# Another order for the first two tiles of a conditioned attention and mixture-of-experts kernel

## The edit

All of it lies ahead of tile 2.

- TensorE: the scores of tile 0 come ahead of the V projection of tile 0. Tile 0 is written out by hand: two halves of the transposed probabilities with the transposes of tile 1's conditioned rows between them, then K, Q and V of tile 1, the multiplication with V, the router rows, and the conditioning of tile 2 ahead of tile 1's scores. The small router products stand inside tile 1.
- VectorE: `shift(0)` comes ahead of `c_add(1)` and `v_spread(0)`; the language setup is moved to tile 1; the scaled bias of the output projection (`bo_rz`) is made just ahead of `shift(0)`. The scaling of Wo by `rz` goes to GpSimd, and ScalarE first copies the LoRA product of Wo out of PSUM.
- Loads: bo, bv and the token half of x for tile 0 go from ScalarE's queue to GpSimd's, behind a wait for tile 0's condition weights; the larger constants, `lora_a` and `lora_aT` go out later on ScalarE's queue; SyncE loads the condition weights and x of tiles 2 and 3 ahead of the shared weights.
- The ALiBi table arrives as bf16 pairs packed in int32, half the bytes, and the cast is gone.

```diff
         rest_loads = [
-            (ba..., a["lora_ba"]), (consts[:, EARLY:], a["consts"][:, EARLY:]),
-            (lang_i[:, :], a["lang_of"]), (lang_b[:, :], a["lang_rows"]),
-            (a_rows, a["lora_a"]), (aT..., a["lora_aT"])]
+            (ba..., a["lora_ba"]), (lang_i[:, :], a["lang_of"]), (lang_b[:, :], a["lang_rows"])]
+        late_loads = [
+            (consts[:, EARLY:], a["consts"][:, EARLY:]), (a_rows, a["lora_a"]), (aT..., a["lora_aT"])]
...
# SyncE
-            load_tile(1, True)
+            load_x(1, 1)
+            load_condition(1, 1)
+            sp.wait_ge(c_ok, 1)
+            load_condition(2, 0)
+            sp.wait_ge(xbo_sb, 1)
+            load_x(2, 0)
             n = PROJECTIONS[3]
             sp.dma_start(wm[n]..., a["wT"][n]).then_inc(d_wT[n], 16)
             sp.dma_start(bs2_bc[:, :], a["bs2_rows"]).then_inc(d_bs2, 16)
+            load_tile(3, True)
             for j in range(NJS):
                 load_first(j, a["ws1"][j])
             load_be1(0)
-            load_tile(2, False)
-            load_tile(3, True)
...
# GpSimd
+            pool.wait_ge(d_cw[0], 32)
+            for dst, src in near_loads:
+                pool.dma_start(dst, src).then_inc(d_near, 16)
+            pool.dma_start(x_in[0][:, 0:D], a["x_both"][0, :, 0:D]).then_inc(d_first_x, 16)
...
-            pool.wait_ge(s_hot, 1)
-            nc.gpsimd.tensor_copy(lrows[...], lang_hot)
+            pool.wait_ge(s_out_low, 1)
+            nc.gpsimd.tensor_tensor(flat, flat, rz.to_broadcast([P, KC * D]), ALU.mult).then_inc(s_mrgc, 1)
...
# ScalarE
-            for dst, src in near_loads:
-                act.dma_start(dst, src).then_inc(d_near, 16)
-            act.dma_start(x_in[0][:, 0:D], a["x_both"][0, :, 0:D]).then_inc(d_first_x, 16)
...
+            act.wait_ge(s_mrg, 4)
+            copy(low_out, ps[:, 7, :]).then_inc(low_out_sb, 1)
             cT_copy(0)
             act.wait_ge(s_first, 1)
             q_copy(0)
-            tile_steps(0, between=routers_copy)
+            for dst, src in late_loads:
+                act.dma_start(dst, src).then_inc(d_late, 16)
+            exps(0)
+            cT_copy(1)
+            pT_copy(0)
+            q_copy(1)
+            inverse_wide(0)
+            routers_copy()
...
# VectorE
-            dve.wait_ge(d_near, NEAR)
-            V.tensor_scalar(bo_rz, bo_bc, rz, None, ALU.mult).then_inc(s_first, 1)
             c_add(0, False)
             low_rank_weight(1, PROJECTIONS[1])
             low_rank_weight(2, PROJECTIONS[2])
             k_spread(0)
-            dve.wait_ge(d_ali, 16)
-            V.tensor_copy(ali, ali_f).then_inc(s_const, 1)
+            dve.wait_ge(d_near, NEAR)
+            V.tensor_scalar(bo_rz, bo_bc, rz, None, ALU.mult).then_inc(s_first, 1)
+            shift(0)
             c_add(1, True)
             dve.wait_ge(s_zero, 3)
             v_spread(0, False)
-            tile_steps(0, False, lang_setup)
-            tile_steps(1, True, router_setup)
+            pT_copy(0)
+            k_spread(1)
+            sums(0)
+            v_spread(1, True)
+            invert(0)
+            low_rank_weight(3, PROJECTIONS[3])
+            c_add(2, False)
+            tile_steps(1, True, late_setup, router_consts, lang_setup_rest)
...
# TensorE
             project_q(0)
+            pe.wait_ge(d_ali, 16)
+            score(0)
             pe.wait_ge(s_mrgc, 3)
             project_v(0)
             condition(1, True)
-            pe.wait_ge(s_const, 1)
-            tile_steps(0, False, 0, between=router_rows)
-            pe.wait_ge(s_sp1c, 1)
-            pe.wait_ge(s_zero, 4)
-            router_products()
-            pe.wait_ge(s_mrgc, 4)
-            tile_steps(1, True, 0, single=(0, 0, 16))
+            prob_transpose(0, range(4))
+            c_transpose(1)
+            prob_transpose(0, range(4, 8))
+            project_k(1)
+            project_q(1)
+            project_v(1)
+            pe.wait_ge(low_out_sb, 1)
+            attend(0, False)
+            router_rows()
+            condition(2, False)
+            tile_steps(1, True, 0, single=(0, 0, 16), between=lambda: pe.wait_ge(s_mrgc, 4), behind=router_products)
```

More of the change, by code:

```diff
@@ L90, in adaln_attn_moe @@
         sh_x = sb("unit_rows_T", [P, 2, U])
+        low_out = sh_x[:, :, :].rearrange("p h n -> p (h n)")
         sh_lang = sb("unit_lang", [P, 2, 2, U // S], bf16)
@@ L152, in adaln_attn_moe @@
         lang_tmp = cut(B)
-        ali_f = cut(ALI)
-        ali = cut(ALI // 2).bitcast(bf16)
+        ali_pairs = cut(ALI // 2)
+        ali = ali_pairs.bitcast(bf16)
         ba = sb("ba", [P, KC, NLR + 32])
@@ L207, in adaln_attn_moe @@
             "p (j h n) -> p j h n", h=2, n=P) for g in range(2)]
-        d_cat, d_first, d_near, d_ali, d_rest, d_low, d_first_x, d_bs2, d_zero = [sem(n) for n in (
-            "d_cat", "d_first", "d_near", "d_ali", "d_rest", "d_low", "d_first_x", "d_bs2", "d_zero")]
+        d_cat, d_first, d_near, d_ali, d_rest, d_late, d_low, d_first_x, d_bs2, d_zero = [sem(n) for n in (
+            "d_cat", "d_first", "d_near", "d_ali", "d_rest", "d_late", "d_low", "d_first_x", "d_bs2", "d_zero")]
         d_wT = [sem(f"d_wT{c}") for c in "qkvo"]
@@ L222, in adaln_attn_moe @@
         l_sum, l_cut = sem("l_sum"), sem("l_cut")
-        s_first, s_values = sem("s_first"), sem("s_values")
+        s_out_low = sem("s_out_low")
+        s_first, s_values, low_out_sb = sem("s_first"), sem("s_values"), sem("low_out_sb")
         s_zero, s_row_rest, s_pad, lrow_sb = sem("s_zero"), sem("s_row_rest"), sem("s_pad"), sem("lrow_sb")
@@ L251, in adaln_attn_moe @@
         rest_loads = [
-            (ba[:, :, :].rearrange("p c n -> p (c n)"), a["lora_ba"]), (consts[:, EARLY:], a["consts"][:, EARLY:]),
-            (lang_i[:, :], a["lang_of"]), (lang_b[:, :], a["lang_rows"]),
-            (a_rows, a["lora_a"]), (aT.rearrange("p c l n -> p (c l n)"), a["lora_aT"])]
+            (ba[:, :, :].rearrange("p c n -> p (c n)"), a["lora_ba"]), (lang_i[:, :], a["lang_of"]),
+            (lang_b[:, :], a["lang_rows"])]
+        late_loads = [
+            (consts[:, EARLY:], a["consts"][:, EARLY:]), (a_rows, a["lora_a"]),
+            (aT.rearrange("p c l n -> p (c l n)"), a["lora_aT"])]
+        LATE = 16 * len(late_loads)
         FIRST, NEAR, REST = 16 * 2, 16 * len(near_loads), 16 * len(rest_loads)
@@ L315, in _ @@
             sp.dma_start(wm[n].rearrange("p c n -> p (c n)"), a["wT"][n]).then_inc(d_wT[n], 16)
-            sp.dma_start(ali_f, a["alibi"]).then_inc(d_ali, 16)
+            sp.dma_start(ali_pairs.bitcast(i32), a["alibi"]).then_inc(d_ali, 16)
             n = PROJECTIONS[2]
             sp.dma_start(wm[n].rearrange("p c n -> p (c n)"), a["wT"][n]).then_inc(d_wT[n], 16)
-            load_tile(1, True)
+            load_x(1, 1)
[4 more added lines that the diff above has]
+            load_x(2, 0)
             n = PROJECTIONS[3]
@@ L450, in _ @@
             residual_c(1, True)
-            pool.wait_ge(s_hot, 1)
-            nc.gpsimd.tensor_copy(lrows[:, :, NLR:NLR + NLANG], lang_hot).then_inc(s_row_rest, 1)
+            pool.wait_ge(s_out_low, 1)
+            flat = wm[3].rearrange("p c n -> p (c n)")
+            nc.gpsimd.tensor_tensor(flat, flat, rz.to_broadcast([P, KC * D]), ALU.mult).then_inc(s_mrgc, 1)
             pool.wait_ge(s_pad, 1)
@@ L466, in _ @@
             tile_steps(1, True)
+            pool.wait_ge(s_hot, 1)
+            nc.gpsimd.tensor_copy(lrows[:, :, NLR:NLR + NLANG], lang_hot).then_inc(s_row_rest, 1)
             tile_steps(2, False)
@@ L743, in low_rank_weight @@
             def low_rank_weight(at, n):
-                dve.wait_ge(s_mrg, at + 1)
+                if n < 3:
+                    dve.wait_ge(s_mrg, at + 1)
+                else:
+                    dve.wait_ge(low_out_sb, 1)
                 dve.wait_ge(d_wT[n], 16)
                 flat = wm[n].rearrange("p c n -> p (c n)")
-                ins = V.scalar_tensor_tensor(out=flat, in0=ps[:, 7 if n == 3 else n, :], scalar=1.0 / LR, in1=flat,
+                ins = V.scalar_tensor_tensor(out=flat, in0=ps[:, n, :] if n < 3 else low_out, scalar=1.0 / LR, in1=flat,
                                              op0=ALU.mult, op1=ALU.add)
@@ L751, in low_rank_weight @@
                 else:
-                    link(ins)
-                    V.tensor_scalar(flat, flat, rz, None, ALU.mult).then_inc(s_mrgc, 1)
+                    ins.then_inc(s_out_low, 1)
             def c_add(i, odd):
@@ L876, in lang_setup @@
             def lang_setup():
-                low_rank_weight(3, PROJECTIONS[3])
                 dve.wait_ge(d_rest, REST)
@@ L884, in lang_setup, with late_setup, lang_setup_rest, tile_steps @@
                 ins.then_inc(s_hot, 1)
+            def late_setup():
+                dve.wait_ge(d_late, LATE)
+                lang_routers()
+            def lang_setup_rest():
+                lang_setup()
                 dve.wait_ge(s_hot, 1)
-                lang_routers()
```

(16 more changed lines are left out.)

## The program it belongs to

```python
c = einsum("bsi,bij->bsj", x, cond_weight[cat]) + cond_bias[cat]      # a weight per sequence
q, k, v = (lora_linear(c, W, b, A, B) for each of q, k, v)            # x @ W.T + b + x @ A.T @ B.T / 8
p = softmax(q @ k.T / 4 + slope[h] * (pos_k - pos_q))                 # 16 heads of 16, ALiBi
x = x + c + rezero * lora_linear(p @ v, Wo, bo, Ao, Bo)
y = einsum(x, lora_A[lang], lora_B[lang]) + lang_embed[lang]          # rank 16, 4 languages
x = x + shared_geglu_ffn(y) + sum(w_e * geglu_ffn_e(y) for e in top2(router(y)))   # 12 experts
```

## The kernel as it stood

| | before |
|---|---|
| time, median of three | 803.03 us |
| the profiled execution's own time | 802.67 us |
| its span | 800.9 us |
| TensorE matmul busy | 780.7 us (97%) |
| VectorE / ScalarE / GpSimd busy | 577.5 / 298.9 / 405.3 us |
| chain that ended last | TensorE 90%, VectorE 5%, issue 2%, DMA 1% |
| data moved | 86.11 MB |
| DMA, first twentieth of the span | engines 8 and 5 tenths busy, 270 and 166 GB/s |

### Profiler output for the unedited kernel

One profiled execution on the slowest core, in us unless ns is written; L12 is line 12 of the kernel. 1 busy time (PEld: TensorE's weight loads), 2 busy tenths in 40 slices (PEclk: granted clock), 3 DMA queues, 4 the chain that ended last, 5 costly groups with the idle time before them and its releaser, 6 DMA issues.

```text
span 800.9 us, 27814 instructions
## 1 busy us (share of the span) xinstructions
PE 780.7 (97%) x9379; PEld 658.8 (82%) x9380; DVE 577.5 (72%) x1382; ACT 298.9 (37%) x915; POOL 405.3 (51%) x511
## 2 busy tenths in 40 slices
PE   7999999999999999999999999999999999999994
PEld 6788888888888888777778888888888888888883
DVE  3999888888888788679885666666666666776661
ACT  1454444444444445542223333333333333333330
POOL 3143244444444444302011777777777777777762
PEclk9999999999999999999999999999999999999998
DMA  8553355555556564058733222332222322232222
GB/s 270 166 183 100 114 171 181 182 183 183 182 182 180 176 184 140 2 168 259 228 108 131 36 35 35 34 39 36 34 34 34 40 35 34 34 40 36 34 31 26
DMA packets 49325, 86.11 MB, mean 108 GB/s; under 512 B 7298, under 2 KB 27970, under 8 KB 49122
## 3 DMA queue, kind: packets, MB, share of 16 engines
q1 hardware_dynamic: 33778, 68.83, 27.1%
q0 software_dynamic: 13888, 15.13, 14.4%
q10 hardware_dynamic: 1584, 1.10, 0.5%
HBM read 68.48 MB, written 16.55 MB: 106 GB/s over the span
## 4 chain that ended last, share of the span: by engine, by line
PE 90%; DVE 5%; issue 2%; DMA 1%; SPq 1%; POOL 0%; DVEq 0%; ACT 0%
PE ps L1576 24%; PE ps L1563 13%; PE ps L1235 7%; PE ps L1474 6%; PE ps L1333 4%; PE ps L1557 4%; PE ps L1251 4%; PE ps L1307 3%; PE ps L1463 3%; PE ps L1280 3%; PE ps L1220 3%; PE ps L1544 2%; PE ps L1340 2%; PE ps L1293 2%; PE ps L1322 2%
## 5 line engine op out<-in xcount | busy, mean ns | idle before, releaser
L1576 PE MATMUL ps<-arena,stage 128*128 x900 | 206.6, 380 | 0.0
L1576 PEld LDWEIGHTS ps<-arena,stage 128*128 128x128 f32 x900 | 165.4, 190 | 19.4
L504 POOL DMA_INDIRECT out_dram<-stage,to_row x75 | 120.6, 1608 | 76.0 <-DVE stage L1144 67.2
L707 ACT ACTIVATE stage<-ps 128x384 f32<-128x384 f32 x150 | 65.4, 488 | 241.8 <-PE ps L1563 241.8
L1563 PE MATMUL ps<-token_rows,token_rows_T 64*128 64x128 f32 x1800 | 129.2, 272 | 0.0
L1563 PEld LDWEIGHTS ps<-token_rows,token_rows_T 64*128 64x128 f32 x1800 | 118.8, 189 | 1.7
L496 POOL DMA_INDIRECT token_rows<-gated_rows,from_row x75 | 75.0, 1001 | 61.2 <-DVE to_row L1023 38.5
L1118 DVE COPY token_rows<-ps 128x128 f32<-128x128 f32 x75 | 21.9, 292 | 110.7 <-PE ps L1545 110.7
L408 POOL TENSOR_TENSOR arena<-arena 128x256 f32<-128x256 f32 x32 | 23.4, 731 | 138.1 <-DVE arena L833 130.8
L1128 DVE TENSOR_TENSOR stage<-ps,stage 128x384 f32<-128x384 f32 x150 | 76.0, 549 | 1.8 <-ACT stage L707 1.8
L794 DVE TENSOR_REDUCE arena<-ps 128x8 f32<-128x512 f32 x64 | 43.9, 686 | 39.0 <-PE ps L1271 38.6
(11 more groups left out here) (173 smaller groups left out, 1470.7 us busy)
## 6 DMA issues: line engine op xcount, KB each, us to landing
stage<-in_we_dram SPq DMA_DIRECT2D x36, 512.0 KB, 4.8
arena<-in_cond_w_dram SPq DMA_DIRECT2D x64, 256.0 KB, 2.9
arena<-in_we_dram SPq DMA_DIRECT2D x12, 768.0 KB, 5.7
arena<-in_x_both_dram SPq DMA_DIRECT2D x31, 256.0 KB, 2.7
arena<-in_L_cond_bias_dram SPq DMA_DIRECT2D x64, 64.0 KB, 2.9
out_dram<-arena SPq DMA_DIRECT2D x32, 128.0 KB, 2.0
be_bc<-in_be_rows_dram SPq DMA_DIRECT2D x13, 192.0 KB, 3.8
gated_rows<-token_rows POOLq DMA_DIRECT2D x2, 1152.0 KB, 11.5
```

The lines of the kernel that those rows point to most:

```text
L504: pool.indirect_dma_start(out_rows, bass.IndirectOffsetOnAxis(to_row[:, t:t + 1], 0), y_sb[t % YR], None, compute_op=ALU.add).then_inc(d_a ...
L707: nc.scalar.activation(g_sb[hf].rearrange("p (j n) -> p j n", n=P), first_out[1][:, :, hf, :], ACT.Gelu).then_inc(g_ok, 1)
L1576: last = mm(ps[:, 4 + s % 2, 0:D], actT_sb[s % 2][:, hf, j * P:(j + 1) * P], arena[:, ds(e * E2 + (NJ * hf + j) * D, D)], start=(hf == 0 a ...
```

## Measured

About level: a run takes 0.33% less time than it did.

| | before | after |
|---|---|---|
| time, median of the runs made together with the result | 803.76 us (8 runs, 802.36 to 804.88) | 800.29 us (8 runs, 799.96 to 802.64) |
| ratio of the runs | | 0.9967, 95% interval 0.9957 to 0.9976 |
| span of the profiled execution | 800.9 us | 798.5 us |
| first K projection starts | 12.63 us | 11.11 us |
| scores of tile 0 / 1 / 2 / 3 start | 17.46 / 27.19 / 36.48 / 46.01 us | 13.96 / 23.82 / 34.17 / 43.60 us |

The kernel is 0.33% faster (0.24 to 0.43%), about 2.65 us of 803. (The two medians of the table lie 3.5 us apart; the ratio on record is the smaller difference, and this text goes by it.) The two profiled executions differ by 2.4 us: 2.3 us are won when tile 2's scores start (36.48 against 34.17), 2.4 us at tile 3's, and 2.4 us are still there at the end. Nothing behind tile 3 gives or takes.

What follows compares the result with a forecast made beforehand. The first tile waits for loads; behind that TensorE is nearly always busy and holds the chain until tile 3. Loads and order were subtracted: 803.0 - 1.1 - 0.7 = 801.2 us, range 799.6 to 802.9.

Steps and rivals of the forecast that it cites:

- The loads, 1.1 us: First 10 us: about 0.9 MB leaves the crowded start, so condition bias and three weights land earlier; 1.1 us won.
- The bound of 1.6 us from TensorE's filler work: Head of tile 0: filler work lets the first transposes start at 10.2 instead of 11.78, so at most 1.6 us.
- The order, 0.7 us: Tile 0's scores start some 2 us earlier, mostly not kept; 0.5 to 0.9 us won by tile 2's scores, 0.7 taken.
- the wait for Q's copy: TensorE, ahead of tile 2's scores: a new wait for Q's copy under the new order, 0.8 us.
- the wait for tile 1's sum behind shift(0): TensorE waits anew for tile 1's condition sum, which now stands behind shift(0) on VectorE, 0.5 us.
- the router products in tile 1: Tile 1 on TensorE takes in the router products, 0.57 and 0.35 us; tile 2's scores at 36.0 instead of 36.5.
- VectorE's longer tile 1: Tile 1 gets about 1.3 us of language setup; tile 3's condition sum ends near tile 2's scores, costing nothing.
- The tail: Behind tile 2 the program is the same and should carry the gain to the end.
- The way to the other side: Late bo holds shift(0), VectorE's longer tile 1 holds TensorE: 2 us lost against 1 won, 804.0 us; slower by over 0.2%: 0.07.

## Afterwards

### Why the prediction was right in its time and wrong in its terms

The prediction was 801.2 us, 799.6 to 802.9, for two terms that it added: 1.1 us from loads that land earlier and 0.7 us from the order. Measured were 800.29 us, ratio 0.9967 (0.9957 to 0.9976), a gain of 2.65 us where 1.8 were forecast.

**The main cause** is that tile 0's scores no longer stand behind tile 1's conditioning. Before, TensorE ran the conditioning of tile 1 at 16.44 us, when tile 1's weights had come, and VectorE its sum at 17.57, after 1.82 us of idling. TensorE's scores of tile 0 (17.46) and VectorE's shift(0), the maxima and the subtraction for these scores (18.79), came after these in program order, though Q and K had been ready since 15.49. With the scores ahead, they start at 13.96 and shift(0) at 14.84; the sum of tile 1 runs at 17.55 as ever, behind it. With this one piece of order undone in the changed kernel, the time was 803.82 us and 1.0003 of before (0.9991 to 1.0015): nothing was left of the gain. In its trace TensorE stood idle for 2.12 us until tile 1's condition weights came, and tile 0's scores started at 17.55. So the gain needs this piece. It does not show what the piece is worth by itself, since the rest of the new order is laid out around it: with it undone, tile 2's scores came 1.3 us later than before the change.

**The loads, 1.1 us.** In the changed kernel the first K projection moved from 12.63 to 11.11 us, 1.5 us. The bound of 1.6 us from TensorE's filler work was good: the first transposes were put at 10.2 and ran at 10.26. Two things were not foreseen. First, the start of K was not what held the old kernel: the chain of waits that ended last ran through V's weights (merged at 14.01) and tile 1's conditioning. Second, which bytes did it, where one would guess wrong from the issue times. Putting the constants, `lora_a` and `lora_aT` (0.46 MB) back to the start cost tile 2's scores 1.4 us; putting bo, bv and x (0.32 MB) back on ScalarE's queue ahead of them cost 0.3 us, although these are issued earlier. These are single executions, and the 0.3 us is within what landings vary by. The condition bias is issued on SyncE's queue and these loads on ScalarE's, and still they delayed it: its second half landed 5.4 us after issue with the 0.46 MB at the start, 4.2 with the 0.32 MB, 3.3 in the changed kernel. The Trainium skill, "DMA: Bandwidth & Descriptors", section "Issuing engines are not separate DMA queues", says that transfers issued by any engine run on the same 16 DMA engines and interleave. The runs agree. What GpSimd's queue by itself is worth is not shown, as the move to it also put bo, bv and x some 5 us later.

**The order, 0.7 us, was sized too small.** The new order with nearly the old loads had a ratio of 0.9973 (0.9962 to 0.9985), which is 1.2 to 3.1 us. The pieces that the prediction named were read well: the wait for Q's copy (0.8 expected, 0.83 measured), the wait for tile 1's sum behind shift(0) (0.5, measured 0.40), the router products in tile 1. From the first K projection to tile 2's scores the traces show 23.85 us before and 23.06 after, 0.8 us less, which looks like the 0.7. But it isn't what the order is worth: the 23.85 hold waits for V's weights and for tile 1's data, and with the new loads under the old order the same stretch took 25.36.

**The terms were added, and the traces speak against it.** The prediction held that behind the first loads "TensorE is nearly always busy", so that a microsecond won there stays won in either order. With the new loads under the old order, and Wo loaded in time, the first K projection was at 11.10 us and tile 2's scores still at 36.46 (36.48 before), ratio 0.999 (0.9977 to 1.0003). The gain had turned into waits for tile 1's weights (1.21 us) and for tile 0's residual, which held tile 1's sum until 17.55 (2.73 us); the residual was late because the new loads fetch x late. With the order changed under nearly the old loads, tile 2's scores came at 35.38. So, by tile 2's scores in the traces, the loads are worth 0.0 us under the old order and 1.2 under the new one, and the order is worth 1.1 us under the old loads (up to 0.45 of it from earlier weights) and 2.3 under the new ones. The times cannot confirm this: the two ratios multiply to 0.9963, inside the interval of the whole change. What they do say is that most of the gain comes with the order alone, while the prediction gave the larger part to the loads. That its total came near is partly luck: the order brought more than it was given, the loads by themselves no gain that can be told.

**VectorE's longer tile 1 costs nothing**, as predicted: the condition sum for tile 3 ran at 33.70, ahead of tile 2's scores at 34.17. **The tail carries the gain**: 2.3 us at tile 2, 2.4 at tile 3 and at the end.

**The way to the other side** that was named was that the bias of the output projection (bo), now loaded late from GpSimd's queue, holds shift(0). It had a true core: VectorE waited 0.31 us for bo and bv in the changed kernel, at 13.46. It didn't hold shift(0), which waited for the scores until 14.84. Under the old order it was x, loaded late by the same queue, that held tile 1's sum until 17.55.

### What to carry to other kernels

Before adding an early gain to a late one, look for the first instruction in program order behind both that waits for something else; a gain ahead of it is kept only up to that wait. If such a wait is for the next tile's data, put the present tile's longest chain of other engines in front of it, here scores and shift. When loads crowd a start, put off the bytes that are not needed yet, whatever queue they are on, and undo each group alone, as the one that is issued first need not be the one that delays. And when a split rests on one trace of each kernel, first see how far the same load's landing moves from trace to trace.

### What the runs showed of the hardware

- The landing of one and the same load can differ by about a microsecond from one execution to another. In four kernels that issue the same loads until 10 us, V's weights (256 KB, issued at 7.2 to 7.4 us) landed 3.3, 3.5, 4.4 and 4.5 us after their issue.
- TensorE's clock was once low for longer than the hole ahead of it. With the new loads under the old order TensorE was busy 0.62 of the 2 us from 24 to 26, with a hole of 1.38 us, and its granted clock was 0.50 to 0.56 from 27 to 34 us, the 1.2 GHz level, though it was busy for nearly all of that. In the same kernel with Wo loaded early, a hole of 0.78 us at that place was followed by no such stretch. That the hole was the cause is not shown: these are two executions, and this one had slow matmuls at its start as well (last point). The Trainium skill, "TensorE: Matmul & The Clock Gate", section "Part 1: The HAM clock gate", says that the half rate is the resting state and activity releases it; the rows agree in kind, as the clock fell behind a partly idle stretch and was back at full rate behind a busy one.
- Executions of one kernel differ in their clock, and their times go with it. Of 19 runs of the kernel before on one chip, one of 2585 us is left out; of the other 18, the five with a mean granted clock below 0.9945 averaged 804.7 us and the other 13 averaged 802.9. The ten of the new order under the old loads had two below it, the eight of the changed kernel one. This may be why the timed gain of the order alone (1.6 us by the medians) is larger than that of its trace (0.9 us); it was not tested.
- In the kernel with the new loads and the old order, 16 LoRA matmuls at 5.4 us took 2.09 us and 36 filler matmuls 3.40 us, against 1.15 and 2.18 in the same kernel with Wo loaded early, which differs from it only later, in a stretch for which the clock column shows 1.00. The column did not show what slowed them, and the cause stays open.
